# Placing half of the edge sort written out and regrouped, two tables of whole rows, inverse degrees as a column

### Which function is being tuned?

```python
edge_index = jnp.stack([src, dst])
x = _layernorm(x + _L0_gnn_ref(x, edge_index, node_vec, W, att))
x = _layernorm(x + _L1_gnn_ref(x, edge_index, edge_weight1, ...))   # conv1, conv2
x = _layernorm(x + _L2_gnn_ref(x, edge_index, ...))
x = _layernorm(x + _L3_gnn_ref(x, ..., src, dst))                   # sage0, sage1, sage2

def _spect_conv(x, edge_index, edge_attr, w, b):
    msg = edge_attr[:, 0:1] * x[src]
    h = segment_sum(msg, dst)
    return h @ w + b

def _sage_conv(h, src, dst, Ws, Wn, b):
    summed = segment_sum(h[src], dst)
    deg = segment_sum(ones, dst)
    neigh = summed / maximum(deg, 1.0)[:, None]
    return h @ Ws.T + neigh @ Wn.T + b
```

### Which lines change?

It does four things.

1. The placing half is written out for all 49 blocks instead of looped. In it, VectorE's rank operations stand between the waits for TensorE's look-ups, instead of all ahead of them. The copies of keys and payload into staging buffers are left out: the operations read `k.payload` directly.
2. In both halves the reciprocal root of the variance is no longer computed on GpSimd (an addition and a power) but as a square root on ScalarE and a reciprocal on VectorE. The offset is found after the block's one-hots, and normalising and storing each lag by one block more.
3. conv2 and sage2 write their results into two tables of whole rows (`products`, `by_target`) and not into the halves of one. value and last read each with a transfer of its own. layer0 clears the second of these tables too.
4. The sage phases hold the inverse degrees as a column in SBUF. They are multiplied in on ScalarE when it copies the product out of PSUM, four activations a block; the broadcast line of them and VectorE's multiplication are left out.

```diff
+def all_blocks(blocks, body, unroll):
+    for b in range(blocks):
+        body(b, b % unroll, b // unroll)

 # sort_edges, SyncE
-                beside(store_x, 2, False)(b, s, turn)
+                beside(store_x, 3, False)(b, s, turn)
...
-            run_blocks(sp, EDGE_BLOCKS, placing, 4)
+            all_blocks(EDGE_BLOCKS, placing, 4)
 # sort_edges, VectorE
             def find_offset(m, q, t):
-                dve.wait_ge(rstd_done, m + 1)
+                dve.wait_ge(root_done, m + 1)
...
+                dve.reciprocal(rstd[:, q, :], root[:, q, :]).then_inc(rstd_done, 1)
+                dve.wait_ge(rstd_done, m + 1)
                 dve.scalar_tensor_tensor(offset[:, q, :], mv[:, q, :, 0], -1.0, rstd[:, q, :], ALU.mult, ALU.mult).then_inc(offset_done, 1)
...
             def counting(b, s, turn):
+                two_slots(count)(b, s, turn)
                 beside(find_offset, 1, False)(b, s, turn)
-                two_slots(count)(b, s, turn)
                 beside(statistics, 0, False)(b, s, turn)
...
-                dve.tensor_copy(key_now[w][:, s, :], k.payload[w][:, bass.ds(b * TB, TB), 0]).then_inc(keys_staged[w], 1)
...
             def place_block(b, s4, turn4):
-                beside(find_offset, 1, True)(b, s4, turn4)
                 for w in BOTH:
                     prepare(w, b, s, turn)
-                for w in BOTH:
-                    rank_block(w, b, s, turn)
+                beside(find_offset, 1, True)(b, s4, turn4)
                 beside(statistics, 0, True)(b, s4, turn4)
                 for j in range(TB):
                     for w in BOTH:
+                        dve.scalar_tensor_tensor(junk2[:, w, j, :], key_row[w][:, s, j * P:(j + 1) * P], k.payload[w][:, b * TB + j, 0:1], k.before[:, :],
+                                                 ALU.is_equal, ALU.mult, accum_out=rank[w][:, s, j:j + 1]).then_inc(ranked[w], 1)
+                    for w in BOTH:
                         dve.wait_ge(looked[w], b * TB + (j + 1))
                         dve.scalar_tensor_tensor(junk[:, w, j, :], look[w][:, j % 2, 0:NCOL], 1.0, oh_col[w][:, s, j, :], ...)
...
-                    dve.tensor_copy(cargo[w][:, s, :, :], k.payload[w][:, bass.ds(b * TB, TB), :]).then_inc(cargo_ready[w], 1)
-            run_blocks(dve, EDGE_BLOCKS, place_block, 4)
+            all_blocks(EDGE_BLOCKS, place_block, 4)
 # sort_edges, TensorE
-            run_blocks(pe, EDGE_BLOCKS, place_block)
+            all_blocks(EDGE_BLOCKS, place_block, 2)
 # sort_edges, ScalarE
+                act.activation(root[:, q, :], mv[:, q, :, 1], ACT.Sqrt, bias=k.eps[:, 0:1]).then_inc(root_done, 1)
...
-            run_blocks(act, EDGE_BLOCKS, keep, 4)
+            all_blocks(EDGE_BLOCKS, keep, 4)
 # sort_edges, GpSimd
-                pool.tensor_tensor(shifted[:, q, :], mv[:, q, :, 1], k.eps[:, :], ALU.add).then_inc(shift_done, 1)
-                pool.wait_ge(shift_done, m + 1)
-                pool.tensor_tensor(rstd[:, q, :], shifted[:, q, :], k.neg_half[:, :], ALU.pow).then_inc(rstd_done, 1)
...
-                                                in_=cargo[w][:, s, j, :], in_offset=None).then_inc(sent[w][s], 16)
+                                                in_=k.payload[w][:, b * TB + j, :], in_offset=None).then_inc(sent[w][s], 16)
...
-            run_blocks(pool, EDGE_BLOCKS, placing, 4)
+            all_blocks(EDGE_BLOCKS, send, 2)
 # layer0, SyncE
-                for pair in k.pair:
-                    sp.dma_start(pair[bass.ds(b * PART, PART), D:2 * D].rearrange("(p r) c -> p r c", p=P),
+                for rows in (k.pair[0][:, D:2 * D], k.pair[1][:, D:2 * D], k.apart[1]):
+                    sp.dma_start(rows[bass.ds(b * PART, PART), :].rearrange("(p r) c -> p r c", p=P),
                                  zeros[:, :].rearrange("p (r c) -> p r c", c=D)).then_inc(halves_clear, 16)
 # layer: conv2 and sage2 get pair = (products, by_target)
+        ends, at_ends = (pair[1], k.at_end[1]) if apart else (pair.rearrange("r (h c) -> (r h) c", h=2), k.at_pair)
...
-                sp.dma_start(scale[:, s, :], as_row(line[cols]).to_broadcast([P, BLK])).then_inc(lines_in[s], 16)
+                if not mean:
+                    sp.dma_start(scale[:, s, :], as_row(k.weight_dram[1][cols]).to_broadcast([P, BLK])).then_inc(lines_in[s], 16)
...
-                act.copy(y[:, s, :], p_y[:, :]).then_inc(y_ready, 1)
+                if mean:
+                    for j in range(TB):
+                        cols = slice(j * D, (j + 1) * D)
+                        ins = act.activation(y[:, s, cols], p_y[:, cols], ACT.Identity, scale=k.inv[:, bass.ds(b * TB + j, 1)])
...
-                dve.tensor_tensor(avg[:, s % 2, :], total[:, s % 2, :], scale[:, s, :], ALU.mult).then_inc(avg_done, 1)
 # node_pass: value and last
-                sp.dma_start(a[:, s, :].rearrange("p (j c) -> p j c", j=TB), block_rows(a_table, b)).then_inc(a_in[s], 16)
+                for i, table in enumerate(tables):
+                    sp.dma_start(a[:, s, i * BLK:(i + 1) * BLK].rearrange("p (j c) -> p j c", j=TB), block_rows(table, b)).then_inc(a_in[s], 16)
```

More of the change, by code:

```diff
@@ L292, in sort_edges @@
         stats, mv = sb("stats", [P, 4, TB, 6]), sb("mv", [P, 4, TB, 2])
-        shifted, rstd, offset = (sb(n, [P, 4, TB]) for n in ("shifted", "rstd", "offset"))
+        root, rstd, offset = (sb(n, [P, 4, TB]) for n in ("root", "rstd", "offset"))
         total = [ps(f"total{w}", [P, 512]) for w in BOTH]
@@ L308, in sort_edges @@
         x_in, stored = ([sem(f"{n}{q}") for q in range(4)] for n in ("x_in", "stored"))
-        stats_done, aggr_done, shift_done, rstd_done, offset_done, xn_done = (
-            sem(n) for n in ("stats_done", "aggr_done", "shift_done", "rstd_done", "offset_done", "xn_done"))
+        stats_done, aggr_done, root_done, rstd_done, offset_done, xn_done = (
+            sem(n) for n in ("stats_done", "aggr_done", "root_done", "rstd_done", "offset_done", "xn_done"))
         block = nc.Block()
@@ L372, in placing @@
                 beside(load_x, 0, True)(b, s, turn)
-                beside(store_x, 2, True)(b, s, turn)
+                beside(store_x, 3, True)(b, s, turn)
             run_blocks(sp, EDGE_BLOCKS, counting, 4)
-            run_blocks(sp, EDGE_BLOCKS, placing, 4)
-            finish_nodes(store_x, 2)
+            all_blocks(EDGE_BLOCKS, placing, 4)
+            finish_nodes(store_x, 3)
             for q in range(4):
@@ L455, in prepare @@
                 make_onehots(dve, w, b, s, onehots2[w])
-                dve.tensor_copy(key_now[w][:, s, :], k.payload[w][:, bass.ds(b * TB, TB), 0]).then_inc(keys_staged[w], 1)
[L459 to L467, removed]
             def place_block(b, s4, turn4):
                 s, turn = s4 % 2, turn4 * 2 + s4 // 2
-                beside(find_offset, 1, True)(b, s4, turn4)
                 for w in BOTH:
                     prepare(w, b, s, turn)
+                beside(find_offset, 1, True)(b, s4, turn4)
+                beside(statistics, 0, True)(b, s4, turn4)
                 for w in BOTH:
-                    rank_block(w, b, s, turn)
-                    if later(b, 1):
-                        dve.wait_ge(found_ok[w], b * TB)
-                beside(statistics, 0, True)(b, s4, turn4)
+                    dve.wait_ge(rows_in[w][s], turn * 16 + 16)
+                    if later(b):
+                        dve.wait_ge(place_ready[w], b - 1)
                 for j in range(TB):
                     for w in BOTH:
+                        if later(b, 1):
+                            dve.wait_ge(ranked[w], b * TB + j - 3)
+                        dve.scalar_tensor_tensor(junk2[:, w, j, :], key_row[w][:, s, j * P:(j + 1) * P], k.payload[w][:, b * TB + j, 0:1], k.before[:, :],
+                                                 ALU.is_equal, ALU.mult, accum_out=rank[w][:, s, j:j + 1]).then_inc(ranked[w], 1)
+                    for w in BOTH:
                         dve.wait_ge(looked[w], b * TB + (j + 1))
+                        if later(b, 1):
+                            dve.wait_ge(found_ok[w], b * TB + j - 3)
                         dve.scalar_tensor_tensor(junk[:, w, j, :], look[w][:, j % 2, 0:NCOL], 1.0, oh_col[w][:, s, j, :],
@@ L551, in normalise, with find_root @@
                 return piece
+            def find_root(m, q, t):
+                act.wait_ge(aggr_done, m * TB + TB)
+                if later(m, 4):
+                    act.wait_ge(rstd_done, m - 3)
+                act.activation(root[:, q, :], mv[:, q, :, 1], ACT.Sqrt, bias=k.eps[:, 0:1]).then_inc(root_done, 1)
             act.wait_ge(nv_in, 32)
@@ L556, in counting @@
                 for j in range(TB):
-                    beside(normalise(j), 1, False)(b, s, turn)
+                    beside(normalise(j), 2, False)(b, s, turn)
                 beside(keep_nv, 0, False)(b, s, turn)
+                beside(find_root, 0, False)(b, s, turn)
             run_blocks(act, EDGE_BLOCKS, counting, 4)
@@ L572, in keep @@
```

(48 more changed lines are left out.)

53 lines of the change are left out of this document (23 added, 30 removed).

### What does the profiler show before the change?

How to read it: one execution, slowest core, us unless ns; L and a number is a source line. 1 busy time by engine, 2 the same in 40 slices (tenths; PEclk the granted TensorE clock), 3 DMA queues, 4 the chain that set the end, 5 groups by cost and what they waited for, 6 DMA issues and landing times. The chain is left out here.

```text
span 6652.7 us, 93973 instructions
## 1 busy us (share of the span) xinstructions
PE 4373.8 (66%) x17989; PEld 2627.6 (39%) x17989; DVE 4452.9 (67%) x13586; ACT 2854.5 (43%) x5929; POOL 4350.1 (65%) x4820
## 2 busy tenths in 40 slices
PE   4566663444468878865588887999956656655530
PEld 1133332333345545533355554444434444433320
DVE  6788885777744456679788886888833345555668
ACT  2244442444434434457533334888822223322237
POOL 1166665777767777743477774666667777777766
PEclk6588886777789999999999998999977778889975
DMA  3333334444467779889633331323257678889989
GB/s 115 129 105 93 93 97 120 140 139 139 115 176 208 203 246 279 276 289 373 237 85 84 86 82 64 104 99 104 93 182 209 203 252 277 276 274 321 327 289 339
DMA packets 900528, 1217.69 MB, mean 183 GB/s; under 512 B 125383, under 2 KB 532122, under 8 KB 900294
## 3 DMA queue, kind: packets, MB, share of 16 engines
q1 hardware_dynamic: 774130, 968.42, 46.2%
q0 software_dynamic: 122304, 245.49, 12.3%
q10 hardware_dynamic: 3910, 1.98, 0.1%
HBM read 789.45 MB, written 426.51 MB: 183 GB/s over the span
## 5 line engine op out<-in xcount | busy, mean ns | idle before, releaser
L1040 POOL DMA_INDIRECT pair<-sage_y,at_pair x588 | 587.9, 1000 | 203.7 <-issue 168.8
L597 POOL DMA_INDIRECT sorted<-sort_cargo,sort_place x392 | 389.2, 993 | 217.1 <-issue 114.1
L1032 POOL DMA_INDIRECT sage_rows<-pair,at_other x392 | 392.4, 1001 | 131.7 <-issue 117.4
L1040 POOL DMA_INDIRECT pair<-conv_y,at_pair x392 | 385.2, 983 | 135.2 <-issue 113.3
L1132 PE MATMUL sage_p_m<-sage_ut,all_w 128*128 128x512 f32 x588 | 372.1, 719 | 152.0 <-DVE sage_ot L1243 148.3
L1161 ACT ACTIVATE sage_ut<-sage_p_t 128x512 f32<-128x512 f32 x294 | 175.9, 598 | 599.2 <-PE sage_p_t L1118 571.3
L1920 PE MATMUL ffn_p_h<-ffn_xt,Wf 128*128 128x512 f32 x784 | 402.6, 596 | 3.0 <-ACT ffn_xt L1950 3.0
L1928 PE MATMUL ffn_p_f<-ffn_hidden,Wf 128*128 128x512 f32 x784 | 399.8, 592 | 0.0
L530 PE MATMUL sort_look<-sort_base,sort_oh_turned 128*128 128x391 f32 x784 | 357.1, 584 | 10.6 <-DVE sort_junk L483 10.6
L1243 DVE TENSOR_SCALAR sage_ot<-sage_p_m,vec 128x512 f32<-128x512 f32 x196 | 146.0, 745 | 318.3 <-PE sage_p_m L1132 317.7
L1957 ACT ACTIVATE ffn_hidden<-ffn_p_h,vec 128x512 f32<-128x512 f32 x392 | 268.8, 686 | 143.2 <-PE ffn_p_h L1920 143.2
(11 more groups left out here) (317 smaller groups left out, 14452.3 us busy)
## 6 DMA issues: line engine op xcount, KB each, us to landing
sage_a<-pair SPq DMA_DIRECT2D x196, 512.0 KB, 7.0
pair<-sage_yo SPq DMA_DIRECT2D x294, 256.0 KB
pair<-layer_zeros SPq DMA_DIRECT2D x98, 512.0 KB
pair<-conv_yo SPq DMA_DIRECT2D x196, 256.0 KB
conv_a<-pair SPq DMA_DIRECT2D x98, 512.0 KB, 5.4
value_a<-pair SPq DMA_DIRECT2D x98, 512.0 KB
last_a<-pair SPq DMA_DIRECT2D x98, 512.0 KB
sage_same<-same SPq DMA_DIRECT2D x147, 256.0 KB
```

Source lines behind the costliest of these rows:

```text
L597: pool.indirect_dma_start(out=k.sorted_dram[w][:, :], out_offset=bass.IndirectOffsetOnAxis(ap=place[w][:, s, j:j + 1], axis=0), in_=cargo[ ...
L1032: pool.indirect_dma_start(out=rows[:, b % 4, j * W:(j + 1) * W], out_offset=None, in_=source[0:NPAD, :], in_offset=bass.IndirectOffsetOnAx ...
L1040: pool.indirect_dma_start(out=halves, out_offset=bass.IndirectOffsetOnAxis(ap=k.at_pair[:, t:t + 1], axis=0), in_=y[:, b % 4, j * D:(j + 1 ...
```

### What were the times without the change?

| | before |
|---|---|
| median of 3 runs | 6651.19 us (6647.87 to 6654.49) |
| time of the profiled execution | 6654.49 us |
| span of its trace | 6652.7 us |
| busy: PE, DVE, ACT, POOL | 66%, 67%, 43%, 65% |
| granted TensorE clock, mean | 0.851 |
| DMA | 1217.69 MB, mean 183 GB/s |

### Faster or slower?

Change in run time: -2.5%.

| | before | after |
|---|---|---|
| median | 6649.53 us (6641.92 to 6654.49, 4 runs) | 6483.17 us (6478.99 to 6484.08, 4 runs) |
| profiled execution, its span | 6654.49 us, 6652.7 us | span 6477.2 us |
| DMA packets and MB | 900,528 and 1217.69 | 839,169 and 1204.88 |
| counting half: last histogram matmul | 341.7 us | 278.8 us |
| placing half: first to last `sort_place` | 359.5 to 1031.0 us | 300.1 to 865.9 us |

The kernel is faster by 166 us: the ratio is 0.975, with a 95% interval of 0.9733 to 0.9766. When layer0 starts (the start of that load), the changed kernel is already 168.8 us ahead: 62.9 us come from the counting half and 105.7 us from the placing half (671.5 us to 565.8 us between the first and the last place). The rest of the program takes about as long as it did.

The account below looks back on a forecast made before the run. It took VectorE to pace counting, VectorE and TensorE alternately to pace placing, and GpSimd to issue nearly without pause in conv2 and sage2. 62 + 90 + 30 - 5 = 177 us less gave about 6475 us, range 6425 to 6550 us.

Parts of the forecast that it names:

- Counting half, forecast 62 us less: Counting half: finding the offset behind the next block's one-hots covers VectorE's 69.9 us wait for GpSimd's power; 62 us less.
- the 8 us that the prediction charged for the reciprocal: Counting half: the added VectorE reciprocal, at 163 ns like its neighbour, gives back 8 us.
- Placing half, forecast 90 us less: Placing half: turns removed, look-up waits filled, copies dropped; 90 us less, 12.0 us a block instead of about 13.8.
- the waits for look-ups: Placing half: ranks fill VectorE's look-up waits, 45.6 us before, of which 35 us were counted as gain.
- The turns of the loop: Placing half: writing out removes 42.7 us at VectorE's loop turns, shown as issue ahead of the offset.
- The dropped copies, less the reciprocal: Placing half: dropping four small copies a block against one reciprocal gives about 12 us.
- conv and sage phases, forecast 30 us less: Four conv and sage phases: whole-row stores and, in sage, one broadcast line less ease the DMA; 30 us less allowed.
- value and last, forecast 5 us more: value and last: the same bytes in pieces half as long; 5 us more for both together.
- layer0, forecast no change: layer0: the extra clearing should hide.
- The way to slower: Placing half: code fetches stall VectorE every block, 148 us more, less 62 for counting: 6737 us; slower had chance 0.04.

### Why was the prediction right, and where one term of it failed?

The forecast was 6475 us, between 6425 and 6550 us; the median came out at 6483 us, 166 us less than before where 177 us had been forecast. The direction, the range and the place of the gain were right, but one term of the sum did not come at all and another was too small. That the total came within 11 us is in part luck: the placing half gave 16 us more than its term, and the conv and sage phases 30 us less than theirs.

**The main cause.** The gain is the edge sort's, and no other part's. With everything changed but the sort, the kernel took 6654 us against 6652 us for the kernel before (ratio 1.0006, 0.9996 to 1.0015). In the trace the counting half ends 62.9 us sooner and the placing half is 105.7 us shorter. VectorE sets the pace of both halves, and what went is its idle time and some of its work: 69.9 us of waiting for GpSimd's power in the counting half; in the placing half 42.7 us at the turns of the loop, 36 us of waiting for look-ups, and 22 us of copies beyond what the new reciprocal takes.

**Counting half, forecast 62 us less: 62.9 us.** VectorE idled 69.9 us in 48 waits for GpSimd's power, since it asked for the result at once; asking after the next block's one-hots covers the wait. Exchanging these two lines alone, with the root left on GpSimd, took the kernel to 6575 us, 77 us less. So the order was the cause. The rest of the change made this half 12.7 us longer than the exchange alone, against the 8 us that the prediction charged for the reciprocal: the reciprocal is busy for 8.5 us and VectorE idles 1.7 us between it and the offset. The near hit of 62 us is a gain and a cost that were both forecast somewhat too small (75.6 less 12.7 us).

**Placing half, forecast 90 us less: 105.7 us.** It was to come from three parts. The ranks were to fill the waits for look-ups, counted as 35 us: these waits fell from 45.6 to 9.4 us, and with the ranks put back together ahead of the look-ups the kernel took 30 us more. The turns of the loop were counted as 42.7 us, and no pause at a turn is left. (The prediction divided these by eleven turns and got 3.9 us; the trace has ten, of 4.3 us on average.) The dropped copies, less the reciprocal, were counted as 12 us, and this term was too small: the copies took 30.4 us and the reciprocal takes 8.3 us, so they give 22 us. The three make 101 of the 105.7 us.

The parts lean on each other, though. With the changed kernel put back in loops, and with one of the two copies, it took 74 us more: 51 us stood at the ten turns, and 15 us were the copies. These came nearly in full, as VectorE is busy 95% of the placing half without the loops and has hardly another wait in which they could hide. The kernel before, with nothing but the writing out, gained only 32 us (20 to 45): VectorE's wait for look-ups grew from 45.6 to 69.2 us, while TensorE's granted clock fell from 0.85 to 0.77. What sets that clock was not found out. In the placing half the writing out alone gave 25 us and the rest alone, with one of the two copies still in, 27 us; both together gave 105.7 us.

**conv and sage phases, forecast 30 us less: nothing.** This is the step that failed. The prediction divided 525 us by 392 indirect DMAs, got 1.34 us each, and took the excess over the bare instruction for the fullness of the DMA. The trace of the kernel before had the answer: an indirect DMA mostly takes GpSimd about 0.96 us, followed by 0.30 us of issue, whether the DMA engines are busy 47% of the time (layer0) or 91% (conv2). 392 times 1.26 us are 494 us; the remaining 31 us of the 525 us are some longer instructions, some waits for ScalarE's copy, and the head and tail of the phase with no issue in them. Nor do the longer ones go by the DMA's load: layer2's gathers took 997 ns on average at a DMA share of 0.31, conv2's 1010 ns at 0.91. After the change the median of conv2's gathers went from 963 to 960 ns, and that of the gathers of sage1 and sage2 likewise, with the DMA share down by up to 0.09. In sage2 the gathers did get a little quicker on average (1029 to 1003 ns, some 5 us in all), but the scatters waited 10 us for ScalarE, which now copies in four activations and not one. The four phases (conv2, sage0, sage1, sage2) took 525, 516, 518 and 524 us before and 525, 518, 515 and 522 us after. The Trainium skill, page "DMA: Bandwidth & Descriptors", section "SWDGE vs HWDGE vs iDMA", says that for a DMA issued from GpSimd one of its own processor cores computes the descriptors in software; by that, one would expect an issue time that does not shrink with the traffic, and the trace agrees in the median (963 and 960 ns).

**value and last, forecast 5 us more; layer0, forecast no change.** value went from 382 to 384 us and last from 222 to 223 us, with pieces of half the length at the same GB/s. layer0 kept its 770 us with a third table to clear.

**The way to slower.** Stalls for fetching the written-out code at every block did not come: 1.2 us of issue are all that is left ahead of VectorE's operations in the placing half of the changed kernel, and the two instruction queues moved 1.94 MB in all against 1.81 MB before.

**What the change had to avoid.** Moving the root to ScalarE puts a wait for VectorE's statistics in the middle of ScalarE's queue, ahead of copies that TensorE needs. With the statistics behind the ranks, as they used to stand, ScalarE waited 86.5 us for them and the kernel took 6564 us, 51 us more than with the ranks alone put together. The changed order, statistics first, is what keeps that wait at 9 us. Whether the root's move away from GpSimd pays in the placing half was not tried alone.

### What carries over to other kernels?

Ask for another engine's result as late as the data allows, and put work that depends on nothing between the waits for a partner rather than ahead of them all: these two reorderings cost nothing and gave 77 and 30 us. Do not add up what changes gave alone: here two parts gave 25 and 27 us each by itself and 106 us together. When an operation moves to another in-order queue, look at what stands behind it there and bring its input forward too. Before counting on lighter traffic, see whether the issuing instruction's own duration is any different in a phase where the DMA engines are half idle.

### What did the runs show of the hardware?

- The turn of a loop of four placing blocks cost VectorE 4.3 us before (42.7 us over 10 turns) and 5.1 us in the looped form of the changed kernel, up to 6.2 us. The loop of four counting blocks, on the same engine, paused far less: 3.3 us over 10 turns in the changed kernel, at most 0.4 us each. By the stretches of the kernel before, a placing block has about 63 instruction records on VectorE (3028 in 48), and a counting block about 25 (1197 in 48). The Trainium skill, page "Advanced Engine Details and Errata", section "ISA Cache", says that an engine's instructions are held in two cache lines of 256 instructions each. Four placing blocks make some 250 records and four counting blocks 100; the records leave out waits and branches, so whether the longer body outgrows the cache, and whether that is the pause, is not shown. No run changed the length of a body alone. The same page's section "Control Flow Timing" gives a compare-and-branch about 108 ns; the pause measured is some forty times that.
- Straight-line code of 49 placing blocks, by contrast, ran almost without pauses: 1.2 us of issue in all on VectorE.
- TensorE's mean granted clock over the placing half differed among kernels with the same 1,536 matmuls: 0.77 in the kernel before written out, 0.85 in the kernel before, 0.88 in the changed kernel put back in loops, 0.90 in each of the two with the ranks put together, and 0.92 in the changed kernel. Their busy time was 500 us at the lowest clock and 430 us at the highest. The lowest clock was that of the written-out kernel before, which was itself faster than the looped one (0.85), so a higher clock did not always go with the shorter half.
- ScalarE's square root among copies and linear activations needed one table load at its first use in the sort (1.28 us) and none for the other 97 roots there. The Trainium skill, page "ScalarE: Activation LUTs", section "Table sets: the hidden batching unit", says that the cheap functions are in every set; the trace agrees. In layer0, where the exponential stands beside the root, the trace has two loads of 1.28 us a block, in turn.
